# Table leaves moved from GpSimd to ScalarE in a two-layer attention and expert kernel

### What is the reference?

```python
x = L0_attn_x                                    # (4, 512, 256)
xn = layernorm(x)
x = x + attention0(xn) * silu(mixture_of_experts(xn))    # 16 heads; 7 routed + 1 shared expert
xn = layernorm(x)
s = attention1(xn)                               # 16 heads, latent rank 192 / 64

def _ghost_linear(x, idx, lut):                  # lut: 16 floats, idx: int32 in 0..15
    w = lut[idx]
    return jnp.einsum('bsh,oh->bso', x, w)
gate = _ghost_linear(xn, gate_idx, lut)          # 256 -> 688
up = _ghost_linear(xn, up_idx, lut)              # 256 -> 688
g = silu(_ghost_linear(silu(gate) * up, down_idx, lut))   # 688 -> 256
x = x + s * g
```

### What does the change do?

ScalarE makes the leaves, by an Identity activation with scale and bias, from the 8-bit plane of bit 0; leaf 0 goes straight into the weight buffer, and the copy of ScalarE at the end is gone. There are two buffers of leaves. The bit planes are made for groups of four chunks at a time, four times in all. The padding of 688 columns to 768 is gone, so a chunk has 268 columns where it had 288. The chunks lie elsewhere: none in the start, 2 ahead of the first scores and 6 with the pairs of heads in layer 0, 4 in the experts, 2 between, 2 ahead of the first scores of layer 1 and none with its heads.

```diff
-LUT_START, LUT_HEADS0, LUT_EXPERTS, LUT_BETWEEN, LUT_HEADS1 = 0, range(1, 6), range(6, 9), 9, range(10, 16)
+LUT_RAMP, LUT_HEADS0, LUT_EXPERTS, LUT_BETWEEN = (range(0, 2), range(14, 16)), range(2, 8), range(8, 12), range(12, 14)
+LEFT, RIGHT, ALL_LEAVES = range(0, LUT_HALF // 2), range(LUT_HALF // 2, LUT_HALF), range(LUT_HALF)
...
-def lut_leaves(nc, pool, g, lut, chunk):
-    wait(pool, lut.made, chunk)
-    for i in range(LUT_HALF):
-        nc.gpsimd.tensor_scalar(g["leaf"][:, i, :], g["bit0"][:], g["steps"][:, i:i + 1], g["table"][:, 2 * i:2 * i + 1],
-                                ALU.mult, ALU.add).then_inc(lut.leaves_done, 1)
+def lut_leaves(nc, act, g, lut, chunk, which=ALL_LEAVES):
+    act.wait_ge(lut.bits_done, 5 * (chunk // 4 + 1))
+    wait(act, lut.made, chunk - 1)
+    for i in which:
+        out = g["leaf"][:, chunk % 2, i, :] if i else g["LW"][:, lut_columns(chunk)]
+        nc.scalar.activation(out, lut_bits(g, 0, chunk), ACT.Identity, bias=g["table"][:, 2 * i:2 * i + 1],
+                             scale=g["steps"][:, i:i + 1]).then_inc(lut.leaves_done, 1)
...
+def lut_select_first(nc, dve, g, lut, chunk):
+    pairs = leaf.rearrange("p (n two) c -> p n two c", two=2)[:, 1:]
+    mask = lut_bits(g, 1, chunk)
+    nc.vector.copy_predicated(pairs[:, :, 0, :], mask.unsqueeze(1).to_broadcast([P, LUT_HALF // 2 - 1, LUT_CHUNK]), pairs[:, :, 1, :]
+                              ).then_inc(lut.level_done, 1)
+    nc.vector.copy_predicated(made, mask, leaf[:, 1, :]).then_inc(lut.level_done, 1)
+def lut_select_last(nc, dve, g, lut, chunk):
+    nc.vector.copy_predicated(leaf[:, 4, :], lut_bits(g, 2, chunk), leaf[:, 6, :]).then_inc(lut.level_done, 1)
+    nc.vector.copy_predicated(made, lut_bits(g, 2, chunk), leaf[:, 2, :]).then_inc(lut.level_done, 1)
+    nc.vector.copy_predicated(made, lut_bits(g, 3, chunk), leaf[:, 4, :]).then_inc(lut.made, 1)
...
@@ heads, ScalarE
             queries(0)
+            for chunk in LUT_RAMP[layer]:
+                lut_leaves(nc, act, g, lut, chunk)
...
-                if e == 1 and p - 1 in chunk_of:
-                    lut_keep(nc, act, a, g, lut, chunk_of[p - 1])
                 for i in range(EARLY, TILES):
                     exps(h, i)
+                if p in chunk_of:
+                    lut_leaves(nc, act, g, lut, chunk_of[p], (LEFT, RIGHT)[e])
@@ heads, VectorE
             turns(0)
+            for chunk in LUT_RAMP[layer]:
+                lut_select(nc, dve, g, lut, chunk)
...
-                        lut_select(nc, dve, g, lut, chunk_of[p - 1], LATER_LEVELS)
-                    if p in chunk_of:
-                        lut_prepare(nc, dve, g, lut, chunk_of[p])
+                        lut_select_last(nc, dve, g, lut, chunk_of[p - 1])
+                    if layer == 0 and p in (0, 3):
+                        lut_prepare(nc, dve, g, lut, 1 + p // 3)
@@ between, VectorE
-            lut_prepare(nc, dve, g, lut, LUT_BETWEEN)
+            lut_prepare(nc, dve, g, lut, 3)
...
-            lut_select(nc, dve, g, lut, LUT_BETWEEN)
             for h in range(HALVES):
                 norm.vector_normalise(nc, dve, h)
             folds.vector(nc, dve, 2, 2)
             folds.vector(nc, dve, 3, 3)
+            lut_select(nc, dve, g, lut, LUT_BETWEEN[0])
```

More of the change, by code:

```diff
@@ L287, in lut_columns, with load_index @@
     return slice(chunk * LUT_CHUNK, (chunk + 1) * LUT_CHUNK)
[L290 to L298, removed]
+def load_index(eng, a, g, lut, group):
+    eng.dma_start(g["index"][:, group % 2, :], a["index"][group]).then_inc((lut.index_loaded0, lut.index_loaded1)[group % 2], 16)
@@ L299, in lut_prepare, with lut_bits @@
+def lut_bits(g, bit, chunk):
+    group, part = divmod(chunk, 4)
+    return g["bits"][:, group % 2, bit, part * LUT_CHUNK:(part + 1) * LUT_CHUNK]
+def lut_prepare(nc, dve, g, lut, group):
+    index, bits = g["index"][:, group % 2, :], g["bits"][:, group % 2]
+    words = bits.bitcast(I32)
+    dve.wait_ge((lut.index_loaded0, lut.index_loaded1)[group % 2], 16 * (group // 2 + 1))
     nc.vector.tensor_copy(bits[:, 0, :], index).then_inc(lut.bits_done, 1)
-    nc.vector.tensor_scalar(g["bit0"][:], index, 1, None, ALU.bitwise_and).then_inc(lut.bits_done, 1)
@@ L301, in lut_prepare @@
-    dve.wait_ge(lut.bits_done, 6 * chunk + 1)
+    dve.wait_ge(lut.bits_done, 5 * group + 1)
     for bit in (1, 2, 3, 0):
         if bit == 0:
-            dve.wait_ge(lut.bits_done, 6 * chunk + 5)
-        every = sum((1 << bit if bit else LUT) << (8 * i) for i in range(WORD))
+            dve.wait_ge(lut.bits_done, 5 * group + 4)
+        every = sum(1 << (bit + 8 * i) for i in range(WORD))
         nc.vector.tensor_scalar(words[:, bit, :], words[:, 0, :], every, None, ALU.bitwise_and).then_inc(lut.bits_done, 1)
-def lut_leaves(nc, pool, g, lut, chunk):
-    pool.wait_ge(lut.steps_done, 1)
-    pool.wait_ge(lut.bits_done, 6 * chunk + 2)
-    wait(pool, lut.made, chunk)
-    for i in range(LUT_HALF):
-        nc.gpsimd.tensor_scalar(g["leaf"][:, i, :], g["bit0"][:], g["steps"][:, i:i + 1], g["table"][:, 2 * i:2 * i + 1],
-                                ALU.mult, ALU.add).then_inc(lut.leaves_done, 1)
@@ L319, in lut_select @@
-def lut_select(nc, dve, g, lut, chunk, levels=range(1, LUT_BITS)):
-    leaf, bits = g["leaf"], g["bits"]
-    dve.wait_ge(lut.leaves_done, LUT_HALF * (chunk + 1))
[L323 to L333, removed]
@@ L336, in lut_keep @@
[L336 to L342, removed]
+def lut_leaves(nc, act, g, lut, chunk, which=ALL_LEAVES):
+    act.wait_ge(lut.steps_done, 1)
+    act.wait_ge(lut.bits_done, 5 * (chunk // 4 + 1))
[4 more added lines that the diff above has]
+                             scale=g["steps"][:, i:i + 1]).then_inc(lut.leaves_done, 1)
@@ new lines, in lut_select @@
+def lut_select(nc, dve, g, lut, chunk):
+    lut_select_first(nc, dve, g, lut, chunk)
+    lut_select_last(nc, dve, g, lut, chunk)
+def lut_select_last(nc, dve, g, lut, chunk):
+    leaf, made = g["leaf"][:, chunk % 2], g["LW"][:, lut_columns(chunk)]
+    dve.wait_ge(lut.level_done, 4 * chunk + 2)
+    nc.vector.copy_predicated(leaf[:, 4, :], lut_bits(g, 2, chunk), leaf[:, 6, :]).then_inc(lut.level_done, 1)
+    nc.vector.copy_predicated(made, lut_bits(g, 2, chunk), leaf[:, 2, :]).then_inc(lut.level_done, 1)
+    dve.wait_ge(lut.level_done, 4 * chunk + 4)
+    nc.vector.copy_predicated(made, lut_bits(g, 3, chunk), leaf[:, 4, :]).then_inc(lut.made, 1)
@@ L698, in heads @@
     at = offsets(PLAIN[layer])
-    chunk_of = {p: c for p, c in zip(range(2 - layer, PAIRS - 1), (LUT_HEADS0, LUT_HEADS1)[layer])}
+    chunk_of = {} if layer else dict(enumerate(LUT_HEADS0))
     with Stage(nc, f"{w.name}_hd{layer}") as k:
@@ L1537, in _ @@
                                            op0=ALU.mult, op1=ALU.mult).then_inc(s.kv_ready, 1)
-            for p in (5, 6, 7):
+            folds.vector(nc, dve, 5, 5)
+            lut_select(nc, dve, g, lut, LUT_BETWEEN[1])
+            for p in (6, 7):
                 folds.vector(nc, dve, p, p)
@@ L1555, in finish @@
     BUFS = 3 if OWN <= SEQ // 2 else 2
-    starts = (0, DC * INTER_PAD, 2 * DC * INTER_PAD)
+    starts = (0, DC * INTER, 2 * DC * INTER)
+    rows = [slice(0, min(P, INTER - m * P)) for m in range(IT)]
     with Stage(nc, f"{w.name}_fi", last=True) as k:
@@ L1663, in layouts @@
     f["lane"] = np.arange(EXPERTS, 0, -1, dtype=np.float32)[None]
[L1665 to L1668, removed]
-    f["index"] = np.concatenate([padded(d["L1_ffn_gate_idx"].T, D, INTER_PAD), padded(d["L1_ffn_up_idx"].T, D, INTER_PAD),
-                                 padded(d["L1_ffn_down_idx"].T, INTER_PAD, D)], 1)
-    f["index"] = np.ascontiguousarray(f["index"].reshape(P, LUT_CHUNKS, LUT_CHUNK).transpose(1, 0, 2))
+    packed = lambda i: chunks(i.astype(np.int32)).reshape(P, -1)
+    f["index"] = np.concatenate([packed(d["L1_ffn_gate_idx"].T), packed(d["L1_ffn_up_idx"].T),
+                                 packed(pad_rows(d["L1_ffn_down_idx"].T, IT * P))], 1)
+    f["index"] = np.ascontiguousarray(f["index"].reshape(P, LUT_CHUNKS // 4, LUT_GROUP).transpose(1, 0, 2))
     f["lut"] = d["L1_ffn_lut"][None]
```

66 lines of the change are left out of this document (30 added, 36 removed).

### Where does the old version spend its time?

How to read it: one execution, slowest core, us unless ns; L and a number is a source line. 1 busy time by engine, 2 the same in 40 slices (tenths; PEclk the granted TensorE clock), 3 DMA queues, 4 the chain that set the end, 5 groups by cost and what they waited for, 6 DMA issues and landing times. The chain is left out here.

```text
span 415.7 us, 5639 instructions; the slowest of 8 cores (399.8 to 415.7 us)
## 1 busy us (share of the span) xinstructions
PE 327.8 (79%) x1695; PEld 241.4 (58%) x1695; DVE 224.3 (54%) x522; ACT 186.6 (45%) x508; POOL 200.6 (48%) x237
## 2 busy tenths in 40 slices
PE   5745779876976998979668679758988899679993
PEld 4634457644754677868668667424655555455551
DVE  1631765687659525898986442313666666721111
ACT  3341345554464557645434251504655656652110
POOL 1614554868878423989781400222558887500000
PEclk9866778998788999999697667967999999989998
DMA  6440210141000322562450062000000000000001
GB/s 155 115 139 4 63 46 21 63 140 42 14 18 15 113 81 77 228 220 93 125 193 14 19 177 74 0 0 0 2 2 14 17 16 15 1 2 0 2 0 43
DMA packets 14419, 24.53 MB, mean 59 GB/s; under 512 B 2464, under 2 KB 9008, under 8 KB 14384
## 3 DMA queue, kind: packets, MB, share of 16 engines
q1 hardware_dynamic: 12368, 22.06, 16.7%
q10 hardware_dynamic: 2016, 2.07, 1.9%
HBM read 23.71 MB, written 0.41 MB: 58 GB/s over the span
## 5 line engine op out<-in xcount | busy, mean ns | idle before, releaser
L315 POOL TENSOR_SCALAR first_all_lut_leaf<-first_all_lut_bit,first_all_lut_steps,first_all_lut_table 128x288 f32<-128x288 int32 x128 | 78.6, 628 | 44.2 <-DVE first_all_lut_bits L306 27.3
L916 ACT ACTIVATE first_hd_probs<-first_hd_s_ps,first_hd_negmax 128x128 f32<-128x128 f32 (+2 forms) x96 | 45.1, 473 | 63.0 <-DVE first_hd_negmax L987 62.5
L329 DVE COPY_PREDICATED first_all_lut_leaf<-first_all_lut_bits,first_all_lut_leaf 128x1152 f32<-128x1152 uint8 (+2 forms) x48 | 56.9, 1186 | 7.0 <-POOL first_all_lut_leaf L315 6.3
L827 PE MATMUL first_hd_t_ps<-first_all_identity,first_hd_probs 128*128 128x128 f32 x192 | 36.6, 289 | 25.7 <-ACT first_probsT L923 13.2
L987 DVE TENSOR_REDUCE first_hd_negmax<-first_hd_s_ps 128x1 f32<-128x128 f32 (+2 forms) x96 | 36.6, 415 | 32.3 <-PE first_hd_s_ps L819 32.1
L827 PEld LDWEIGHTS first_hd_t_ps<-first_all_identity,first_hd_probs 128*128 128x128 f32 x192 | 22.3, 145 | 41.7 <-issue 23.2
L1048 POOL TENSOR_TENSOR first_hd_RS<-first_hd_RS,first_at0i_sin 128x384 f32<-128x384 f32 x16 | 17.0, 1061 | 31.8 <-DVE first_hd_RS L982 30.8
L818 PE MATMUL first_hd_s_ps<-first_at0i_KE,first_hd_QE 128*128 128x128 f32 (+2 forms) x48 | 18.4, 490 | 11.1 <-POOL first_at0i_KO L1053 8.8
L923 ACT ACTIVATE first_hd_probsT<-first_hd_t_ps 128x128 f32<-128x128 f32 (+2 forms) x48 | 17.4, 389 | 21.1 <-PE first_hd_t_ps L827 20.9
L923 ACT ACTIVATE first_probsT<-first_hd_t_ps 128x128 f32<-128x128 f32 (+2 forms) x48 | 17.1, 385 | 15.5 <-PE first_hd_t_ps L827 15.5
L819 PE MATMUL first_hd_s_ps<-first_all_causal_mask_bf,first_all_identity_bf 128*128 128x128 bf16 x96 | 22.2, 231 | 0.0
(11 more groups left out here) (245 smaller groups left out, 848.4 us busy)
## 6 DMA issues: line engine op xcount, KB each, us to landing
first_weights_to_fold<-in_fold SPq DMA_DIRECT2D x8, 640.0 KB, 4.5
first_at0i_stage_fold<-in_fold SPq DMA_DIRECT2D x8, 448.0 KB, 3.5
first_at_moe_raw_up<-in_w_up SPq DMA_DIRECT2D x8, 256.0 KB, 3.0
first_at_moe_raw_gate<-in_w_gate SPq DMA_DIRECT2D x8, 256.0 KB, 3.0
first_at_moe_raw_down<-in_w_down SPq DMA_DIRECT2D x8, 256.0 KB, 3.0
first_all_lut_index<-in_index ACTq DMA_DIRECT2D x14, 144.0 KB, 2.2
first_at0i_stage_plain<-in_plain SPq DMA_DIRECT2D x8, 192.0 KB, 3.1
first_plain<-in_plain SPq DMA_DIRECT2D x1, 1024.0 KB, 6.3
```

What stands on the lines that cost most here:

```text
L315: nc.gpsimd.tensor_scalar(g["leaf"][:, i, :], g["bit0"][:], g["steps"][:, i:i + 1], g["table"][:, 2 * i:2 * i + 1], ALU.mult, ALU.add).the ...
L329: nc.vector.copy_predicated(at[:, :, 0, :], mask, at[:, :, gap, :]).then_inc(lut.level_done, 1)
L827: mm = nc.tensor.transpose(t_ps[n % 2][:, j * P:(j + 1) * P], PR[:, h % BACK, starts[i] + j, :], ident[:])
L916: nc.scalar.activation(PR[:, h % BACK, starts[i]:starts[i + 1], :], score(h, i).rearrange("p (j n) -> p j n", j=SEES[i]), ACT.Exp, bias=NM ...
```

### How fast was the old version?

| what | value |
| --- | --- |
| time, median of 3 runs | 422.83 us (421.86 to 422.91) |
| profiled execution | 417.91 us, span of its slowest core (core 5) 415.7 us |
| spans of odd cores | 411.5 to 415.7 us |
| spans of even cores | 399.8 to 406.0 us |
| busy on core 5 | PE 327.8, DVE 224.3, ACT 186.6, POOL 200.6 us |
| heads of layer 0, core 5 | first scores at 36.2 us, last near 170 us |
| heads of layer 1, core 5 | first scores at 279.7 us, finish from 375 us |

### What was predicted before the run?

The prediction saw no single engine bounding the stages with chunks: engines hand over tiles in the heads, VectorE binds the experts. Terms of -7 (heads 1), +2 (ahead of them), -4 (experts), +2 (between), +1 (heads 0) made -6: 417 us, 409 to 425.

### Did it help?

Faster: a run takes 1.2% less time than it did.

The changed kernel took 416.9 us (median of 4 executions, 416.82 to 417.86), the kernel before 422.4 us (421.86 to 422.91): a ratio of 0.9875, 95% interval 0.9854 to 0.9897. It is faster, by 5.5 us or some 1.3%.

The account below looks back on a forecast made before the run.

Parts of the forecast that it names:

- Heads of layer 1, 7 us gained by the missing VectorE work: Heads of layer 1: six chunks leave, over 5 us of VectorE each; TensorE's idle tenth caps the gain, about 7 of 85 us.
- 2 us back for the two chunks ahead of the first scores of layer 1: Ahead of layer 1's first scores: 6.6 us of selects, also waiting for leaves, fill a 5.32 us VectorE wait; 2 us lost.
- Experts, 4 us gained since VectorE's own lookup work shrinks: Experts, taken as bound by VectorE: its lookup work falls from some 17 us to 13, so 4 us gained.
- That alone is worth little, since little waits for it: GpSimd, whole kernel: losing its 78.6 us of leaves brings little by itself, as little waits for GpSimd.
- A select of 3.3 us a chunk, since it has fewer columns: VectorE's selects, all chunks: 1,876 columns in place of 2,016 bring 3.6 us a chunk down to 3.3.
- the bit planes, 25.9 us to 7.0: VectorE's plane work: four word operations, 1.71 us a chunk, done for a group and so paid four times, not sixteen.
- Between, 2 us lost to one more chunk on a serial chain: Stage between experts and layer 1's heads: it holds one chunk more on a serial chain, so 2 us lost.
- Heads of layer 0, 1 us lost: Heads of layer 0: ScalarE and TensorE take 2.9 us more of ScalarE a pair against less on VectorE; 1 us lost.
- A leaf of 0.41 us, from a copy's 0.44: ScalarE's leaves: from a 288-column copy's 440 ns, eight leaves of 268 columns take about 3.3 us a chunk, some 52 in all.
- Start and finish unchanged: Start and finish stages: both keep their times, as do the matmuls' columns.
- The sum, 417 us against 416.9: Whole kernel: stage terms -7 + 2 - 4 + 2 + 1 give -6 us, so 417 us, chance of faster 0.75.
- The prediction's way to the other side: ScalarE's leaves precede work TensorE awaits; half of 45 us added shows in layer 0, experts, between: 428 us; slower 0.18.

### Why was the prediction right in sum and wrong in its steps?

Main cause. The change moved the lookup work of six chunks out of the heads of layer 1, and this stage became 7.2 us shorter (95.1 to 87.9) because VectorE's part of that work left it: the kernel before with only VectorE's part there cut to four columns, and GpSimd's leaves whole, had the stage at 87.8 us and took 411.3 us against 421.1 for the kernel before timed beside it. The heads of layer 0 got the work in exchange, and lost 7.9 us. What leaves the change ahead is that ScalarE makes the leaves. With the leaves of the ten chunks in layer 0's heads and in the experts put back on GpSimd, and the places, plane groups and missing padding kept, the kernel took 424.2 us against 416.9, and was 1.0% slower than the kernel before. No run gave the kernel before the leaves on ScalarE alone, so what that is worth without the new places is not known.

These 7 us sit in the experts and at their end: 75.9 us with GpSimd, 68.0 with ScalarE, 71.0 before with one chunk fewer. GpSimd also makes the low halves of the weights there. VectorE's first-level copies took 3.42 us each against 1.62, one of them 7.11 us, and waited 8.7 us for leaves; 3.1 us are the tail, where the last chunk's leaves stood behind GpSimd's last weight work. How much of the 4.8 us within the loop is the copies held by GpSimd, and how much the waits for its leaves, was not separated.

Point by point, as the prediction had it:

- *Heads of layer 1, 7 us gained by the missing VectorE work.* The mechanism was right, as the run with VectorE's part cut short shows. The size was not worked out: TensorE's idle tenth (18.07 of 20 us) of 85 us is 8 us, and 7 was taken.
- *2 us back for the two chunks ahead of the first scores of layer 1.* It was between nothing and 1 us. VectorE's first row maxima did come 3.7 us later behind the first scores, with a wait of 2.4 us for ScalarE's leaves, but TensorE's scores of the third tile came no later (5.9 us behind the first ones, 6.5 before).
- *Experts, 4 us gained since VectorE's own lookup work shrinks.* The size was near (2.9 us, with one chunk more), the reason was not: VectorE's selects and planes are the same with the leaves on GpSimd, and the experts then take 65.6 us, more than before. What GpSimd does beside VectorE, or makes it wait for, sets it. The prediction's sentence on GpSimd's leaves, "That alone is worth little, since little waits for it", is the step of reasoning that failed here: VectorE's copies did wait.
- *A select of 3.3 us a chunk, since it has fewer columns.* It stayed at 3.6 (57.7 us for 16 chunks, 56.9 before). What VectorE saved is the bit planes, 25.9 us to 7.0, as the prediction also had it.
- *Between, 2 us lost to one more chunk on a serial chain.* The number was met (46.7 to 48.9), the reason is not shown. The changed kernel's code of this stage, untouched, took 44.9 us in the run that cut only VectorE's predicated copies in layer 0's heads to four columns, at a granted clock of 0.81 where it was 0.71, and the code of before took 42.2 to 47.9 us over all traces. A difference of 2.2 us is within what the clock alone does to this stage.
- *Heads of layer 0, 1 us lost.* This is the step that failed: it was 7.9 us. The prediction set ScalarE's added 2.9 us a pair against less work on VectorE, as if they could be netted. VectorE had no less there in all: with six chunks with the pairs and two ahead of the first scores, in place of five, its lookup work in the stage rose from 25.9 to 29.2 us (34 to 155 us of core 5). The six chunks cost 22.8 us, 3.8 each: with them moved to the second heads the stage took 90.6 us against 113.4. With VectorE's selects cut to four columns the stage fell by 9.0 us, with ScalarE's leaves cut by 2.0; each cut left part of the engine's time in place, but VectorE's share is the larger. With the chunks there TensorE's same matmuls also took 87.6 us in place of 77.2, at a clock of 0.85 against 0.94, and it waited 12.5 us more.
- *A leaf of 0.41 us, from a copy's 0.44.* Leaves took 0.60 us each, 0.52 where they overlap, 4.2 us a chunk and not 3.3. Most of a leaf does not depend on its columns: cut to four of them it still took 0.38 us. It mattered little here: with these short leaves the first heads took 2.0 us less.
- *Start and finish unchanged.* The start became 1.5 us shorter by these two traces (34.4 from 35.9), and 0.5 to 1.5 us by all traces with the start of one kernel or the other, as a chunk left it; the finish kept its 48 matmuls of 488 ns.
- *The sum, 417 us against 416.9.* It came out by luck as much as by reason. The stages of the two traces differ by only 1.5 us. Layer 0's heads were off by 7 us, and what makes this up is mostly the kernel before itself: its traced execution, at 417.91 us, was 4.5 us faster than its median. The prediction's way to the other side, ScalarE's time ahead of what TensorE waits for, did not show in the experts, and in layer 0's heads ScalarE's share was the smaller one; its 428 us does not follow from its own figures either, as half of 45 us on top of 417 is 439.

### What carries over to other kernels?

The place of filler work on an in-order engine matters beside its amount: the same six chunks cost 22.8 us in one loop and 16.6 us in the next, and moving them to the second loop brought this kernel from 416.9 to 410.4 us. Where two engines of a loop both get filler, do not net one against the other: measure each cut short, and both away. When you cut an instruction short, read what the short form still costs before you judge by it: leaves of 4 columns in place of 268 kept 379 of 598 ns. And before calling an engine's work free because no one waits for its results, look at what its operand traffic does to its neighbour: compare the minimum with the mean of the neighbour's instructions of one form. Last, where stages of unchanged code differ by 5 us between cores and traces, a difference of 2 us between two traces of a stage shows nothing by itself.

### What did the runs show of the hardware?

- A VectorE predicated copy of 804 columns with its operands in SBUF, 1.05 us by itself, took 7.11 us beside five back-to-back GpSimd subtractions of 1.29 us; others that also began 0.07 us behind a subtraction were held for one or two of them (2.17 and 3.37 us). Means of four such copies were 3.42 us with leaves on GpSimd and 1.62 without.
- ScalarE's Identity activation over 268 columns from 8-bit input, with scale and bias from SBUF, took 598 ns, and 379 ns over 4 columns; its copy of 288 columns of float32 took 440.
- Two cores of a die with identical instructions ran the heads of layer 1 in 95.2 and 100.3 us, at granted clocks of 1.00 and 0.91 in windows of 20 us, with TensorE busy 16.6 to 17.2 of 20 us in both. The same two cores ran the stage ahead of it in 46.7 and 42.2 us, at 0.73 and 0.82. A loop or a stage whose clock falls in some executions does not have one time.
